# Fused two-layer attention on one core: the causal mask of the row scores added by VectorE instead of TensorE, a rebuilt prologue, and new orders on every engine

## The chip, the cores and the metric

The kernel runs on one core of a Trainium2 chip, in one launch. The core has TensorE (PE; its weight loads are the separate row PEld), VectorE (DVE), ScalarE (ACT), GpSimd (POOL) and SyncE (SP), which here issues every transfer. The metric is the device time of the launch in microseconds.

## The reference

32 sequences of 256 tokens and 256 channels go through two layers. Only the part that the change touches needs to be seen in full:

```
qkv = x @ w_attn + b_attn;  16 heads of 16 channels
w  = where(causal, q k^T / 4, -1e5)           # 256 x 256 per head
a_self = softmax(w) v @ w_o + b_o
kv = ctx @ w_attn[:, D:] + b_attn[D:]         # 77 context tokens
a_cross = softmax(q ck^T / 4 + pad_mask) cv @ w_o + b_o
n = LN(x + (a_self + a_cross) / 2)
h = LN(n + gelu(n @ w_fc + b_fc) @ w_m + b_m)
out = h' + relu(h' @ W1^T + b1) @ W2^T + b2,  h' = h + softmax(h ctx^T / 16) ctx
```

## The kernel before

**Stages.** `body(age)` is written once per engine and run for i = 0 to 37. `do(a, step)` in it handles sequence i - a, so each engine works on up to six sequences at once in an order written out by hand, and semaphores alone tie the engines together. In the steady state one pass of the body is one sequence's worth of work: one period. An engine never takes a step early: it waits at the first one whose input or buffer is missing.

**The attention of one sequence.** `project` gives q, k and the context's k in PSUM. ScalarE (`project_high`, L737), VectorE (`project_rest`, L941), ScalarE (`project_mid`, L743) and GpSimd (`project_low`, L1133) split them into three bf16 parts, and SP copies the parts into `stack`, the operand of the score matmuls: 102 rows by 16 heads by 589 columns, one buffer for even and one for odd sequences. `stack_high` issues a small copy of the padding mask (L292) and five copies of the high part (L287), `stack_middle` three copies, `stack_lowest` two. A copy is 128.0, 166.5 or 294.5 KB, 883.5 KB for the high part, 589 for the middle one and 294.5 for the low one. `stack_high` starts with

```
wait(sp, t_ready, T_BANKS * (s.n - 1))
```

because the buffer is free only when the last of the 20 numerator tiles of sequence n - 2 has been computed from it.

**Row scores and maxima.** `row_scores(s, m)`, m = 0 to 17, computes scores with queries on the partitions, for the softmax maxima alone. Tiles 0 to 7 hold two heads of the upper 128 queries (L462), 8 to 11 four heads of the lower 128 (L469), 12 to 17 the context scores (L475). A causal tile starts with a mask matmul, identity times a bf16 tile of 0 and -1e30 (L458 for tiles 0 to 7, L466 for 8 to 11), and the scores accumulate on it. `row_max` (VectorE, L971) reduces each tile. `max_transposes` (PE, L484) turns the maxima round, `max_high` (ScalarE) and `max_low` (VectorE, L977) split them in two parts, `mTh` and `mTl`, and SP's `max_rows` (L283) copies these into two pairs of rows of `stack`, so that the second score matmul subtracts the maximum by itself.

**Numerators.** `numerators(s, q, n)`, four quads q of five tiles n (PE, L498, L501, L505), computes the scores again with keys on the partitions; `exps` (L780) writes the exponentials to `pf`; GpSimd clears what lies above the diagonal (L1143) and splits off a low part (L1149), and `products` (PE, L529) multiplies by the values. The first numerator tile of a sequence, `numerators(s, 0, 0)`, waits for both copies of `max_rows`:

```
if q == 0 and n == 0:
    pe.wait_ge(max_in[s.par], 32 * (s.half + 1))
```

The last one, `numerators(s, 3, 4)` (L505), is what `stack_high` of sequence n + 2 waits for.

**The rest.** `norm`, `add_parts` (VectorE), output projection (L559), two layer norms, an MLP of `up` (L576), gelu (L812) and `down` (L588), four of each per sequence, and the second layer (L604, L613, L621, L631, L641).

**PSUM.** Six banks are shared by a table `TURNS` that lists for each bank its users in PE's order. Before PE writes a bank, `take` waits until the user before has been read. Numerator and row-score tiles share banks 0 to 2.

**SP's body** before is: `max_rows` (age 3), `stack_middle` (2), `stack_lowest` (2), `load_tokens` (3), `load_context` (4), `store` (6), `load_x` (0), `stack_high` (1). Read along the queue, the order per period is high part, maxima, middle and low part. The ages differ from PE's by one because SP's pass i runs while PE is in pass i - 1.

**Prologue.** VectorE clears the mask rows of both `stack` buffers (L908, L909) and parts of `pf` before anything else; SP waits for it and writes eight rows of ones (L325) and the padding mask, then issues 14 other loads (L337, 3.1 MB), and only then the first `stack_high`. The bias of the output projection is folded in pass 1.

## Time and profile before

| | us |
|---|---|
| median of 3 runs (lowest, highest) | 1526.33 (1523.25, 1526.35) |
| the profiled execution, its own time | 1525.86 |
| its span, first to last instruction | 1524.1 |
| mean granted TensorE clock | 0.974 |

The span is what the rows below are placed in; 1.8 us of the execution lie around it. Times in rows are us from the start of the span, "xN" counts instructions, and an f32 matmul of the kernel shows as two records. Square brackets at the end of a timeline row give the engine's idle time before it and what ended it.

### The profile page before, as it was taken

Reading aid. Unit: us, or ns where it says so; the run is one execution under the profiler, and the core shown is the slowest. Engines: PE = TensorE matmul, PEld = TensorE weight load, DVE = VectorE, ACT = ScalarE, POOL = GpSimd, SP = SyncE. Lnnn points to the kernel's source line nnn. Section 1 sums busy time; section 2 is a strip of 40 time slices with the busy share of each in tenths; the row PEclk is TensorE's granted clock in tenths of the full one; section 3 lists DMA queues with packets and bytes.
Section 4 is the critical chain, followed back from the end, with each engine's and each line's share of the span. In section 5 each row is a group of like instructions: output and inputs, shape, how many; then the busy total and the mean of one; then the engine's idle time right before and its main releaser. Section 6 shows DMA issues by size and latency. Waiting matters only on the chain.

```text
span 1524.1 us, 35216 instructions
## 1 busy us (share of the span) xinstructions
PE 1435.7 (94%) x13893; PEld 1249.8 (82%) x13956; DVE 970.4 (64%) x2260; ACT 938.1 (62%) x1921; POOL 1012.1 (66%) x556
## 2 busy tenths in 40 slices
PE   3368999999999999999999999999999999999987
PEld 2257888888888888888888888888888888888875
DVE  6256666667766666776666677766666776666641
ACT  1145666666676666667666666666666667666652
POOL 1067776668767666786676668767666776776750
PEclk7688999999999999999999999999999999999998
DMA  2676566644645665455456644645665455556000
GB/s 84 103 75 71 60 62 75 77 59 60 76 64 59 68 77 65 64 66 70 60 61 77 75 59 61 76 61 64 66 77 63 63 69 68 62 61 68 20 20 14
DMA packets 111363, 98.39 MB, mean 65 GB/s; under 512 B 11008, under 2 KB 89824, under 8 KB 110944
## 3 DMA queue, kind: packets, MB, share of 16 engines
q1 hardware_dynamic: 111200, 96.15, 51.5%
q8 instruction: 111, 1.82, 0.6%
q14 instruction: 52, 0.43, 0.1%
HBM read 28.72 MB, written 8.40 MB: 24 GB/s over the span
## 4 chain that ended last, share of the span: by engine, by line
PE 89%; DVE 2%; DMA 2%; issue 2%; SPq 1%; POOL 1%; ACT 1%; ACTq 0%; DVEq 0%; POOLq 0%
PE bank L588 15%; PE bank L576 14%; PE bank L423 9%; PE o_bank L529 8%; PE bank L462 4%; PE bank L631 4%; PE bank L435 4%; PE bank L498 4%; PE bank L505 3%; PE bank L559 3%; PE bank L641 3%; PE bank L545 3%; PE bank L469 2%; PE bank L475 2%; PE bank L458 2%; PE bank L439 2%
## 5 line engine op out<-in xcount | busy, mean ns | idle before, releaser
L1149 POOL TENSOR_TENSOR pf<-pf 128x2560 f16<-128x2560 f32 x128 | 570.5, 4457 | 90.5 <-ACT pf L780 86.7
L780 ACT ACTIVATE pf<-bank 128x512 f32<-128x512 f32 (+1 forms) x640 | 351.1, 598 | 104.9 <-PE bank L498 97.0
L971 DVE TENSOR_REDUCE mx<-bank 128x2 f32<-128x512 f32 (+3 forms) x576 | 357.2, 649 | 89.9 <-PE bank L462 39.2
L1143 POOL TENSOR_SCALAR_AFFINE_SELECT pf<-pf 128x1024 f32<-128x1024 f32 x128 | 140.0, 1094 | 281.9 <-ACT pf L780 281.9
L576 PE MATMUL bank<-nT,wfc 128*128 128x256 f32 x1024 | 246.7, 384 | 0.0
L588 PE MATMUL bank<-wm,hid 128*128 128x256 f32 x1024 | 244.0, 381 | 0.2 <-ACT hid L812 0.2
L812 ACT ACTIVATE hid<-bank,bfc 128x256 f32<-128x256 f32 x256 | 107.3, 470 | 211.9 <-PE bank L576 211.5
L588 PEld LDWEIGHTS bank<-wm,hid 128*128 128x128 f32 x1024 | 187.3, 190 | 22.8 <-ACT hid L812 0.6
L576 PEld LDWEIGHTS bank<-nT,wfc 128*128 128x128 f32 x1024 | 187.0, 190 | 22.0 <-ACT p L828 0.2
L529 PE MATMUL o_bank<-vp,pf 128*128 128x49 bf16 (+1 forms) x5120 | 168.0, 185 | 2.0 <-POOL pf L1149 2.0
L529 PEld LDWEIGHTS o_bank<-vp,pf 128*128 128x128 bf16 (+3 forms) x5120 | 159.8, 97 | 9.5 <-POOL pf L1149 3.0
L991 DVE TENSOR_TENSOR tmp<-o_bank,rden 128x192 f32<-128x192 f32 x512 | 147.7, 354 | 4.4
L737 ACT ACTIVATE qk_p<-bank,bqk 128x256 bf16<-128x256 f32 (+1 forms) x192 | 71.7, 431 | 121.3 <-PE bank L423 99.7
L423 PE MATMUL bank<-xTs,wqk 128*128 128x256 f32 x512 | 129.4, 397 | 6.1 <-DMA cTs<-in_ctx_chan 5.5
L941 DVE SCALAR_TENSOR_TENSOR qk_r<-bank,bqk,qk_p 128x256 f32<-128x256 f32 (+1 forms) x192 | 71.8, 417 | 91.8 <-ACT qk_p L737 91.7
L999 DVE TENSOR_REDUCE att<-tmp 128x128 f32<-128x768 f32 x128 | 121.4, 948 | 2.2
L423 PEld LDWEIGHTS bank<-xTs,wqk 128*128 128x128 f32 x512 | 96.1, 198 | 18.0 <-DMA bqk<-in_b_qk 5.5
L1016 DVE TENSOR_TENSOR y<-bank,nb 128x512 f32<-128x512 f32 x32 | 22.1, 692 | 137.8 <-PE bank L588 137.8
L498 PE MATMUL bank<-stack 102*128 102x256 bf16 x512 | 93.2, 274 | 13.6 <-issue 8.7
L462 PE MATMUL bank<-stack 98*128 98x256 bf16 x512 | 100.7, 278 | 0.0
L1133 POOL TENSOR_TENSOR qk_p<-qk_r,qk_p 128x1178 bf16<-128x1178 f32 x32 | 72.6, 2267 | 38.0 <-ACT qk_p L743 29.6
L458 PE MATMUL bank<-causal,identb 128*128 128x256 bf16 x256 | 71.1, 278 | 26.8 <-DMA stack<-qk_p 25.8
(102 smaller groups left out, 2432.3 us busy)
## 6 DMA issues: line engine op xcount, KB each, us to landing
stack<-qk_p SPq DMA_DIRECT2D x128, 166.5 KB, 9.2
stack<-qk_p SPq DMA_DIRECT2D x64, 294.5 KB, 5.3
stack<-qk_p SPq DMA_DIRECT2D x128, 128.0 KB, 8.4
xTs<-in_x_chan SPq DMA_DIRECT2D x32, 256.0 KB, 2.6
xt<-in_x_tok SPq DMA_DIRECT2D x32, 256.0 KB, 9.2
out<-o_sb SPq DMA_DIRECT2D x32, 256.0 KB, 2.0
cTs<-in_ctx_chan SPq DMA_DIRECT2D x32, 77.0 KB, 2.6
ct<-in_ctx_tok SPq DMA_DIRECT2D x32, 77.0 KB
```

Source lines behind the costliest of these rows:

```text
L423: mm = nc.tensor.matmul(dst[:, g * width:(g + 1) * width], wqk[:, k, which, g, :], src[s.par][:, k, :], start=g == 0 and k == 0, stop=k == ...
L462: mm = nc.tensor.matmul(o[:, a, :], st[0:R, h, COL_Q + P:COL_Q + S], st[0:R, h, COL_K:COL_K + S], start=False, stop=a == 1, skip_group_che ...
L498: mm = nc.tensor.matmul(t[:, e * S:(e + 1) * S], st[0:ROWS, h, COL_K:COL_K + P], st[0:ROWS, h, COL_Q:COL_Q + S], start=first, stop=last, s ...
L529: mm = nc.tensor.matmul(ob[:, qb, u * HV:(u + 1) * HV], w, vp[s.par][0:rows, blk, QH * q + h4, :], start=first, stop=False, skip_group_che ...
L576: mm = nc.tensor.matmul(dst[:, e * S:(e + 1) * S], wfc[:, k, f * P:(f + 1) * P], nT[:, k, :], start=e == 0 and k == 0, stop=k == KC - 1, s ...
L588: mm = nc.tensor.matmul(dst[:, t * D:(t + 1) * D], hid[:, f, t * P:(t + 1) * P], wm[:, f, :], start=f == 0 and t == 0, stop=f == FC - 1, s ...
L780: nc.scalar.activation(dst, src, ACT.Exp, scale=HD ** -0.5).then_inc(t_done, 1)
L971: v.tensor_reduce(dst, src, AX_X, ALU.max, negate=True).then_inc(s_done, 1)
L991: ins = v.tensor_tensor(tmp[:, t, :, :, e, :], src.rearrange("p h (d k) -> p h d k", k=V_PARTS), rb, ALU.mult)
L999: v.tensor_reduce(att[:, :, q * QH * HD:(q + 1) * QH * HD], tmp[:, :, :, :, :, :].rearrange("p t h d e k -> p t (h d) (e k)"), AX_X, ALU.a ...
L1143: g.affine_select(out=d, in_=d, compare_op=ALU.is_ge, fill=0.0, base=0, pattern=[[0, 2 * QH], [1, P]], channel_multiplier=-1).then_inc(cau ...
L1149: g.tensor_tensor(low(pf[q][:, :]), pf[q][:, :], high(pf[q][:, :]), ALU.subtract).then_inc(pl_ready, 1)
```

## The change

**The mask.** The 12 mask matmuls per sequence are gone, and with them `identb`. A new step `mask_rows(s, m)`, m = 0 to 11, adds the mask tile to the scores in PSUM on VectorE, in place, and `row_max` of these tiles waits for it by a new semaphore `s_masked`:

```diff
                 if m < 8:
                     o = t[:, :].rearrange("p (a c) -> p a c", a=2)
-                    nc.tensor.matmul(o[:, :, P:S], identb[:, :], causal[:, 0:2, :], start=True, stop=False,
-                                     skip_group_check=True)
...
+            def mask_rows(s, m):
+                if s.n == 0 and m == 0:
+                    dve.wait_ge(const_pool, N_CONST_POOL)
+                dve.wait_ge(s_ready, S_BANKS * s.n + m + 1)
+                t = at("row", m)
+                if m < 8:
+                    o, later = t[:, :].rearrange("p (a c) -> p a c", a=2)[:, :, P:S], causal[:, 0:2, :]
+                else:
+                    o, later = t[:, :].rearrange("p (a c) -> p a c", a=4), causal[:, :, :]
+                v.tensor_tensor(o, o, later, ALU.add).then_inc(s_masked, 1)
...
             def row_max(s, m):
-                dve.wait_ge(s_ready, S_BANKS * s.n + m + 1)
+                if m < 12:
+                    dve.wait_ge(s_masked, 12 * s.n + m + 1)
+                else:
+                    dve.wait_ge(s_ready, S_BANKS * s.n + m + 1)
```

**SP's order.** `stack_middle` and `stack_lowest` get the same wait for the numerators of sequence n - 2 as `stack_high`, and the steps stand in another order and at other ages:

```diff
             def stack_middle(s):
+                wait(sp, t_ready, T_BANKS * (s.n - 1))
                 sp.wait_ge(qk_mid, s.n + 1)
                 spread(s, 1, PLACES[1], stack_mid)
 
             def stack_lowest(s):
+                wait(sp, t_ready, T_BANKS * (s.n - 1))
                 sp.wait_ge(qk_low, s.n + 1)
                 spread(s, 2, PLACES[2], stack_low)
+                if s.n == 0:
+                    constant_rows()
+                    other_weights()
...
-                do(3, max_rows)
-                do(2, stack_middle)
-                do(2, stack_lowest)
-                do(3, load_tokens)
-                do(4, load_context)
+                do(0, load_x)
+                do(1, stack_middle)
+                do(1, stack_high)
+                do(2, max_rows)
+                do(1, stack_lowest)
+                do(3, load_context)
+                do(2, load_tokens)
                 do(6, store)
-                do(0, load_x)
-                do(1, stack_high)
```

On SP's queue (`stack<-qk_p` are the copies of q and k parts, 16x8x1178 the one of 294.5 KB, `stack<-mTh` and `stack<-mTl` the maxima) one steady period before reads:

```order
L292 DMA stack<-mask_scratch 2x16x77
L287 DMA stack<-qk_p 16x8x1178
L287 DMA stack<-qk_p 16x16x256 x2
L287 DMA stack<-qk_p 16x16x333 x2
L283 DMA stack<-mTh 2x16x256
L283 DMA stack<-mTl 2x16x256
L287 DMA stack<-qk_p 16x8x1178
L287 DMA stack<-qk_p 16x16x256
L287 DMA stack<-qk_p 16x16x333
L287 DMA stack<-qk_p 16x16x256
L287 DMA stack<-qk_p 16x16x333
L272 DMA xt<-in_x_tok 128x512
```

and of the changed kernel, from the same wait for the numerators on:

```order
L288 DMA stack<-qk_p 16x8x1178
L288 DMA stack<-qk_p 16x16x256
L288 DMA stack<-qk_p 16x16x333
L298 DMA stack<-mask_scratch 2x16x77
L288 DMA stack<-qk_p 16x8x1178
L288 DMA stack<-qk_p 16x16x256 x2
L288 DMA stack<-qk_p 16x16x333 x2
L284 DMA stack<-mTh 2x16x256
L284 DMA stack<-mTl 2x16x256
L288 DMA stack<-qk_p 16x16x256
L288 DMA stack<-qk_p 16x16x333
```

The three copies of the middle part now stand ahead of the high part and the maxima; the two of the low part stand behind the maxima as before.

**PE's order.** Around the turn of a pass before (L435 the values, L484 `max_transposes`, L588 `down`, L576 `up`, L498 the first numerators):

```order
L435 MATMUL bank<-wv,xTs 128x256 x4
L484 MATMUL o_bank<-ident,mx 72x128 x2
L588 MATMUL bank<-wm,hid 128x256 x4
L576 MATMUL bank<-nT,wfc 128x256 x4
L588 MATMUL bank<-wm,hid 128x256 x4
L498 MATMUL bank<-stack 128x256 x4
```

and now (L461, L510, then `project` L440, `down` L612, `products2` L645, and the first numerators L526):

```order
L461 MATMUL bank<-wv,xTs 128x256 x4
L510 MATMUL o_bank<-ident,mx 72x128 x2
L440 MATMUL bank<-xTs,wqk 128x256 x4
L612 MATMUL bank<-wm,hid 128x256 x4
L645 MATMUL bank<-p2T,ct 128x256 x2
L526 MATMUL bank<-stack 128x256 x4
```

Between the maxima and the first numerators stood three MLP steps; now it is two steps of that size and `products2`. The last numerators of a pass stood ahead of `up` 0 and now stand behind it; row scores 0 to 9 stand earlier in the pass, beside the numerators of the first two quads. `up` 3 and `down` 1 moved from age 4 to age 3, and `p2_transposes` from age 5 to 4. ScalarE, VectorE and GpSimd have orders that go with it, and `TURNS` hands the banks round accordingly. On VectorE, at the first row scores of a pass (L961 is `project_rest`, L976 `value_rest`, L988 `mask_rows`, L1007 `row_max`):

```order
L988 TENSOR_TENSOR bank<-bank,causal 128x2x128
L1007 TENSOR_REDUCE mx<-bank 128x2
L988 TENSOR_TENSOR bank<-bank,causal 128x2x128
L961 SCALAR_TENSOR_TENSOR qk_r<-bank,bqk,qk_p 128x77 x2
L1007 TENSOR_REDUCE mx<-bank 128x2
L976 TENSOR_TENSOR v_r<-bank,vp 77x256
L988 TENSOR_TENSOR bank<-bank,causal 128x2x128
L961 SCALAR_TENSOR_TENSOR qk_r<-bank,bqk,qk_p 128x256 x2
L1007 TENSOR_REDUCE mx<-bank 128x2
```

Before, four `row_max` in a row stood there with nothing between; now each has a mask step ahead of it.

**The prologue.** VectorE now clears one of the four mask-row blocks, GpSimd the other three and `pf`, after it has halved `w_o`. SP loads the padding mask second and writes it out as soon as it is scaled. The rows of ones (`constant_rows`) and the 14 other loads (`other_weights`) are issued behind `stack_lowest` of sequence 0. The row scores no longer wait for the rows of ones; the first numerators do. The waits for the other weights stand at their first users, and the bias of the output projection is folded in pass 0 (PE in `o_bank`, VectorE in `output_bias`).

## Rows read from the trace of the kernel before

**Rows 1.** Busy us by window: PE, PEld, DVE, ACT, POOL; clock, DMA share, GB/s.

```profile
600.00:800.00 200.00, 199.54 (x1944) 175.96 (x1952) 133.47 (x316) 134.40 (x278) 142.63 (x78) 1.00 0.56 66
```

**Rows 2.** Timeline of PE over one period: start, us, line, tiles.

```profile
603.28 0.60 PE L498 MATMUL bank<-stack 102*128 102x256 bf16 x4
...
614.44 0.27 PE L458 MATMUL bank<-causal,identb 128*128 128x256 bf16 x1
614.55 0.39 PE L462 MATMUL bank<-stack 98*128 98x256 bf16 x2
...
628.28 0.38 PE L466 MATMUL bank<-causal,identb 128*128 128x512 bf16 x1
628.50 0.39 PE L469 MATMUL bank<-stack 98*128 98x128 bf16 x4
628.73 0.38 PE L505 MATMUL bank<-stack 102*77 102x256 bf16 x2
...
645.58 1.89 PE L588 MATMUL bank<-wm,hid 128*128 128x256 f32 x8
647.30 0.60 PE L498 MATMUL bank<-stack 102*128 102x256 bf16 x4
```

**Rows 3.** Timeline of SP in the same period.

```profile
629.14 0.26 SPq L292 DMA_DIRECT2D stack<-mask_scratch  x1
629.45 3.60 SPq L287 DMA_DIRECT2D stack<-qk_p  x5
...
643.42 0.66 SPq L283 DMA_DIRECT2D stack<-mTl  x1
```

**Rows 4.** The window in which the high part of that period moves.

```profile
631.00:640.00 9.00, 8.94 (x139) 7.98 (x137) 7.90 (x20) 4.53 (x7) 9.00 (x5) 1.00 1.04 97
```

**Rows 5.** Timeline of SP at the start, sequences 0 and 1.

```profile
74.91 3.23 SPq L287 DMA_DIRECT2D stack<-qk_p  x5
82.22 0.64 SPq L283 DMA_DIRECT2D stack<-mTl  x1
...
110.61 3.21 SPq L287 DMA_DIRECT2D stack<-qk_p  x5
121.31 0.66 SPq L283 DMA_DIRECT2D stack<-mTl  x1
```

**Rows 6.** Timeline of PE: first numerators of sequences 0 and 1.

```profile
89.77 1.01 PE L498 MATMUL bank<-stack 102*128 102x256 bf16 x4 [8.74 <-issue]
...
124.13 0.61 PE L498 MATMUL bank<-stack 102*128 102x256 bf16 x4 [3.96 <-DMA stack<-mTl]
```

**Rows 7.** Windows round a wait of PE in the start-up.

```profile
131.99:135.30 3.31, 1.26 (x13) 1.04 (x11) 2.25 (x8) 1.34 (x3) 2.31 (x4) 1.00 0.71 122
135.40:138.70 3.30, 3.30 (x28) 2.77 (x27) 1.61 (x4) 1.69 (x5) 3.30 (x1) 0.50 0.00 0
```

**Rows 8.** Timeline of DVE: operations nearest to the added kind.

```profile
600.20 0.69 DVE L951 TENSOR_TENSOR v_r<-bank,vp 128x512 f32<-128x512 f32 x1 [1.08 <-ACT vp L751]
609.72 0.88 DVE L941 SCALAR_TENSOR_TENSOR qk_r<-bank,bqk,qk_p 128x256 f32<-128x256 f32 x2 [1.85 <-ACT qk_p L737]
```

**Rows 9.** Timeline, all engines, of the prologue.

```profile
26.75 2.07 DVE L941 SCALAR_TENSOR_TENSOR qk_r<-bank,bqk,qk_p 128x256 f32<-128x256 f32 x6
...
33.40 0.34 SPq L337 DMA_DIRECT2D wfc<-in_w_fc  x1
...
40.59 8.04 SPq L287 DMA_DIRECT2D stack<-qk_p  x10
...
47.05 0.72 POOL L1127 TENSOR_TENSOR be1b<-be1b,bmb 128x256 f32<-128x256 f32 x1 [8.13 <-DMA bmb<-in_b_m]
...
63.95 0.37 PE L458 MATMUL bank<-causal,identb 128*128 128x256 bf16 x1 [23.79 <-DMA stack<-qk_p]
```

**Rows 10.** Timeline of PE: first numerators of sequences 3 and 31.

```profile
207.10 0.60 PE L498 MATMUL bank<-stack 102*128 102x256 bf16 x4
...
1434.43 0.60 PE L498 MATMUL bank<-stack 102*128 102x256 bf16 x4
```

More of the change, by code:

```diff
@@ L425, in project, with bias_fold @@
                 mm.then_inc(qk_ready, 1)
+                if s.n == 0 and step == 2:
+                    bias_fold()
+            def bias_fold():
+                pe.wait_ge(bvb_ready, 1)
+                pe.wait_ge(wo_ready, 1)
+                for k in range(KC):
+                    mm = nc.tensor.matmul(ob[:, 1, 0:D], bvb[:, k, :], wo[:, k, :], start=k == 0, stop=k == KC - 1)
+                mm.then_inc(bo_psum, 1)
             def values(s, step):
@@ L532, in products @@
                 mm.then_inc(pv_ready, 1)
-            def bias_fold():
-                pe.wait_ge(bvb_ready, 1)
-                pe.wait_ge(wo_ready, 1)
-                for k in range(KC):
-                    mm = nc.tensor.matmul(bank[5][:, 0:D], bvb[:, k, :], wo[:, k, :], start=k == 0, stop=k == KC - 1)
-                mm.then_inc(bo_psum, 1)
-                pe.wait_ge(bo_ready, 1)
             def transposes(src, dst):
@@ L568, in up @@
             def up(s, j):
+                if s.n == 0 and j == 0:
+                    pe.wait_ge(w_in, 16 * N_LOADS)
                 if j == 0:
@@ L649, in do @@
                         step(s, *args)
-                do(4, down, 1)
-                do(4, up, 3)
+                do(0, project, 0)
                 do(4, down, 2)
+                do(5, products2)
                 do(2, numerators, 0, 0)
@@ L657, in body @@
                 do(2, numerators, 0, 2)
-                do(5, p2_transposes)
                 do(3, att_transposes)
@@ L661, in body @@
                 do(2, numerators, 0, 4)
-                do(0, project, 0)
+                do(1, values, 1)
                 do(2, numerators, 1, 0)
-                do(5, products2)
                 do(2, numerators, 1, 1)
+                do(1, row_scores, 0)
+                do(0, project, 1)
+                do(1, row_scores, 1)
+                do(0, project, 2)
                 do(2, numerators, 1, 2)
+                do(2, numerators, 1, 3)
+                do(1, row_scores, 2)
                 do(3, output_projection)
-                do(2, numerators, 1, 3)
@@ L771, in exps @@
                 src = at("num", 5 * q + n)
+                if s.n == 0 and n == 3:
+                    act.wait_ge(pool_clear, 4 + q)
                 if n < 2:
@@ L943, in project_rest @@
                                            ALU.add, ALU.subtract).then_inc(qk_rest, 1)
+                if s.n == 0 and step == 2:
+                    output_bias()
             def value_rest(s, step):
@@ L1164, in n_scale @@
             def n_scale(s):
+                if s.n == 0:
+                    add_biases()
                 pool.wait_ge(n_ready, 2 * s.n + 2)
```

301 lines of the change are left out of this document (165 added, 136 removed).

## The prediction

> **What bounds the kernel now.** I read the windows of a steady stretch first: PE works 199.54 of 200 us at the full granted clock, VectorE 133.47, ScalarE 134.40, GpSimd 142.63 [rows 1]. So in the steady state PE is the bound, and a TensorE instruction taken out is worth its full pitch, until something else ends last. The timeline of PE then gives the period, from the first numerators of one sequence to those of the next: 603.28 to 647.30, 44.02 us [rows 2]. From the first numerators of sequence 0 at 89.77 [rows 6] the span reads 34.4 us to those of sequence 1 (124.13), 83.0 to those of sequence 3 (207.10), 27 periods of 44.02 or a hair more, one shorter period of 38.8, and 89.7 from 1434.43 to the end [rows 6, 10]. The 89.77 ahead of it are start-up, with PE waiting 23.79 us for the first copies into `stack` [rows 9].
>
> The timeline of SP tells the second thing to watch. When the last numerators (PE, 628.73) are through, SP issues the high part, from 629.14 on; at 631 to 640 the DMA engines are full (share 1.04, 97 GB/s), and 9 us at 97 GB/s are 873 of the part's 905 thousand bytes (883.5 KB), so it is through soon after 640 [rows 2 to 4]. The second copy of the maxima is issued at 643.42, behind nothing, and PE's first numerators at 647.30 did not wait for it. At the start they did: the high part issued at 110.61 and the maxima at 121.31 released PE at 124.13, after 3.96 us idle; the high part of 74.91 and the maxima of 82.22, queued behind it, released PE only at 89.77 [rows 5, 6]. So there is a chain beside PE's: last numerators, copies into `stack`, maxima behind them in the same queue, first numerators. Now it is hidden with little to spare.
>
> **The change, part by part.**
>
> Mask matmuls. A mask matmul of tiles 0 to 7 takes 614.44 to 614.55, 0.11 us of PE, one of tiles 8 to 11 takes 628.28 to 628.50, 0.22 [rows 2] (the 0.27 and 0.38 beside them are latency, pipelined away). Eight and four of them are 1.76 us per sequence: the period that PE needs falls from 44.02 to 42.26. All else that PE does per sequence is the same, in another order.
>
> VectorE. No row shows an add in place in PSUM. The nearest are PSUM operations into SBUF: 0.88 for two of 256 columns, 0.44 each, and 0.69 for one of 512 [rows 8]. Eight and four are 6.3 us per sequence; nothing suggests less than that by more than an overlap of 0.1 each, and twice the price would be 12.6. VectorE works 133.47 of 200, so 29.4 per period; with 6.3 it is 35.7 of some 43.9, 81%. Taken at 6.3 it is hidden beside PE, at 12.6 VectorE would be at 42.0, the bound itself. I take the nearest row. What it can cost is in places: behind the residual and its statistics stand mask 3, mask 4, maximum 3, maximum 4, and PE wants bank 1 again some 3 us after row scores 4. By the durations there is next to no slack; I put 0 to 0.5 us per period on it and 0 in the sum.
>
> The stretch from the last to the next first numerators. From first to last numerators PE takes 25.45 us now (603.28 to 628.73) and 18.57 from there to the next first ones (628.73 to 647.30) [rows 2]. A step of eight records such as `down` takes 1.72 (645.58 to 647.30), and I price the moved steps by it: `products2` has half the records; the bf16 ones by the 0.11 and 0.22 of above. In the new order the first stretch loses `project` 0 (1.73), `products2` (0.87), `p2_transposes` (0.22), row scores 9 (0.44) and nine masks (1.10), and gains `up` 0 (1.73): 22.8. The second is then 42.26 less 22.8, 19.4 us.
>
> The copies in that stretch. Before, it held the high part and the maxima. Now the middle part comes first: 589 KB more, which is 603 thousand bytes, at the 97 GB/s of [rows 4] 6.2 us. The old chain from the first of these issues to PE's start is 13.5 us where the maxima were issued just as the high part ended (110.61 to 124.13), and 14.9 where they waited in the queue behind it and another group followed them (74.91 to 89.77) [rows 5, 6]. With 0.4 from the start of the last numerators to the issue [rows 2, 3] and 0.2 for the mask copy, now in the middle, the new chain is 0.4 + 13.5 + 6.2 + 0.2 = 20.3 at the least and 0.4 + 14.9 + 6.2 = 21.5 at the most. PE arrives after 19.4. So PE will wait 0.9 to 2.1 us before every first numerators, where it waited for nothing. The maxima are issued about 15.7 us after the last numerators, when some 3 us of copies are ahead of them, which is the second case, but only two small copies follow instead of five: I take 1.6. The period is 42.26 + 1.6 = 43.9.
>
> By the Trainium skill (DMA: Bandwidth & Descriptors, "Why a DMA increments its semaphore by 16 and not by 1", and "Queues, rings and completion order") a copy with two rows at its slowest dimension runs on two of the 16 engines only, and each engine takes its descriptors in ring order. By that rule the maxima wait for those two engines' share of the nine copies ahead and no more; as each copy of q and k has 16 rows and loads all engines alike, the rule gives the same chain. No row here shows single engines.
>
> The low part (294.5 KB, 3.1 us at 97 GB/s) lands some 3.5 us behind the maxima; row scores 0, which need it, come 4.6 us after the first numerators: hidden, with 1 us to spare. Token and context loads stand behind it and have a period's time.
>
> Start-up. VectorE's first rests of the projections ran at 26.75 because all the clears stood ahead of them [rows 9]. Now one of the four big ones is left, and ScalarE's high parts come last instead; I estimate the rests at 12, so that with their 2.1 us and the middle part behind them the first copies are issued at about 15. The ten copies then took 23.4 from issue to PE (40.59 to 63.95) [rows 9], so row scores 0 start near 38, not at 63.95. GpSimd's clears delay `project_low` of sequence 0; no row has them, but up to 30 us they stay behind the copies already in the queue (15 + 15.5, nine of them at 97 GB/s). Half of the gain is given back: the 14 weight loads, 13.6 us from the first issue to GpSimd's start on the last (33.40 to 47.05) [rows 9], and the rows of ones now stand between this and sequence 1's copies: about 38 + 12 = 50, + 15.5 + 3 for the maxima, and PE's first numerators are at about 69 in place of 89.77.
>
> The rest. The next three intervals now hold the longer chain: 20.8 + 21, then 43 and 43.5 as more stages fill, 127 in place of 117.3. 27 periods of 43.9 are 1185. The last interval has no copies: 38.8 less 1.8, 37.0. In the tail the MLP steps ahead of the last sequence are two fewer at 1.73 [rows 2] (645.58 to 647.30): 89.7 less 3, 86.7.
>
> Sum: 69 + 127 + 1185 + 37.0 + 86.7 = 1504.7, against 1524.1 for the span. The execution was 1.8 longer than the span, and the median 0.5 above this execution: **1507 us**.
>
> **The rivals.**
>
> *Hidden after all.* If the copies move 10% faster than in [rows 4] when nine stand in the queue, PE never waits and the period is 42.3: 69 + 117 + 1142 + 37.0 + 86.7 = 1451.7, so 1453.5 with the 1.8. For it: PE's 99.8% [rows 1], at which every us counts. Against: the share of 1.04 says the engines are full already, and the shortest chain seen still leaves 0.9.
>
> *The clock falls (the slow side).* In the start-up PE worked only 1.26 of 3.31 us from 131.99 on, waiting for copies, and then the granted clock was 0.50, 1.2 GHz, from 135.4 to 138.7, with PE busy all through it [rows 7]. 3.4 us at half clock give back 1.7 us of work less, in the stretch where PE is the bound. A wait of 1.6 per period may be too short for that, one of 2.0 is not. If the wait is 2.0 and most periods pay, 1.3 on average, the period is 45.6: 69 + 128 + 1231 + 37.0 + 86.7 + 1.8 = 1553.5. It decides from a period of 44.6 on ((1524.1 - 319.7) / 27), that is a wait of about 1.8 with the clock falling in half of the periods.
>
> *VectorE late.* If the adds cost up to double, or bank 1 comes back late, 0.5 to 1 us per period come on top of the wait: 44.4 to 44.9, 1520 to 1533. For it: 81% busy and a maximum that now waits for its add; against: ScalarE and VectorE catch up while PE waits for the copies.
>
> **How the numbers follow.** The forecast's case (wait 0.9 to 1.8, clock held) has 42%, from 1487 (0.9) to 1512 (1.8); the hidden chain 12%; the clock 32%; VectorE late 14%, half of it above the old time. A measurement of this kernel tells about 0.2%, 3 us, from no change: faster 0.55, same 0.08, slower 0.37. The range leaves out the hidden chain and the worst of the clock: 1472 to 1560; the likeliest case alone is 1487 to 1520.
>
> **What would show it.** Right: PE idle once per period, 0.9 to 2.1 us, before the first numerators (L526), ended by a copy of `mTh` or `mTl`; DMA windows full for some 15 us after the last numerators and still full when the maxima are issued; a period of 43.5 to 44.2; first numerators of sequence 0 at 65 to 73; VectorE near 36 us per period. Wrong: PE without waits and a period of 42.3 (the copies moved faster); a granted clock of 0.50 in the steady state; waits of PE for `mx` at the row scores (VectorE late). Most at risk is the size of the wait, since 0.4 us of it are 11 us of the time, then the clock.

## The result, and the profile after

| | kernel before | changed kernel |
|---|---|---|
| median (lowest, highest), us | 1526.34 (1523.25, 1528.99) | 1470.17 (1466.40, 1471.84) |
| span of the profiled execution | 1524.1 | 1470.1 |
| mean granted TensorE clock | 0.974 | 0.973 |

The ratio is 0.9629, 95% interval 0.9603 to 0.9655: 56 us, 3.7% faster. The prediction said 1507.0 with a range of 1472 to 1560. The direction was right, the size was not: the time is 36.8 us below the forecast and 1.8 below the range.

**The steady state.** Busy us by window (PE, PEld, DVE, ACT, POOL), clock, DMA share and GB/s; the first row is the stretch of [rows 1], the second one period:

```profile
600.00:800.00 200.00, 199.92 (x2012) 176.51 (x2010) 161.36 (x387) 136.74 (x281) 145.62 (x82) 1.00 0.58 73
617.40:659.70 42.30, 42.30 (x426) 37.40 (x425) 34.40 (x83) 29.29 (x60) 31.38 (x17) 1.00 0.54 70
```

PE works 199.92 of 200 us. It was to wait once per period; here it never stops. VectorE has gone from 133.47 to 161.36, and is still 38.6 us short of the window. The waits of PE from the first numerators of sequence 3 (194.48) to those of sequence 30 (1337.46), us in total, times, longest:

```profile
PE bank L526 <- DMA stack<-mTl: 1.6, 2, 1.2
PE bank L645 <- DVE v_r L973: 0.7, 1, 0.7
```

The first of these is the predicted wait: 1.6 us not per period but in all 27 together.

**One period, along the chain that the prediction spoke of.** Timeline of PE (answers to [rows 2]):

```profile
617.42 0.60 PE L526 MATMUL bank<-stack 102*128 102x256 bf16 x4
...
640.06 0.38 PE L533 MATMUL bank<-stack 102*77 102x256 bf16 x2
...
655.14 0.38 PE L510 MATMUL o_bank<-ident,mx 128*72 128x128 f32 x2
...
659.68 0.49 PE L526 MATMUL bank<-stack 102*128 102x256 bf16 x3
```

Timeline of ScalarE, VectorE and SP in the same period (answers to [rows 3]):

```profile
640.48 1.90 SPq L288 DMA_DIRECT2D stack<-qk_p  x3
642.42 0.48 SPq L298 DMA_DIRECT2D stack<-mask_scratch  x1
642.95 3.52 SPq L288 DMA_DIRECT2D stack<-qk_p  x5
...
655.56 0.37 ACT L786 ACTIVATE mTh<-o_bank 32x256 bf16<-32x256 f32 x1 [1.32 <-PE o_bank L510]
655.95 0.67 SPq L284 DMA_DIRECT2D stack<-mTh  x1
655.96 0.41 DVE L1013 TENSOR_TENSOR mTl<-o_bank,mTh 32x256 bf16<-32x256 f32 x1 [1.95 <-ACT mTh L786]
656.67 0.63 SPq L284 DMA_DIRECT2D stack<-mTl  x1
```

Windows of that stretch (answer to [rows 4]):

```profile
642.00:656.00 14.00, 14.00 (x172) 12.43 (x171) 11.12 (x26) 6.26 (x15) 11.94 (x6) 1.00 1.17 106
656.00:658.00 2.00, 2.00 (x11) 1.76 (x10) 1.83 (x3) 0.87 (x2) 0.00 (x0) 1.00 0.12 17
```

Read these together. The first to last numerators take 22.64 us, the last to the next first 19.62: PE's own order is as predicted (22.8 and 19.4). When SP issues the maxima, few bytes are left to move (share 0.12 from 656 to 658). The second copy of the maxima, `mTl`, is issued 16.2 us after the first copy of q and k, because PE's transposes at 655.14 and two short steps on ScalarE and VectorE make the maxima then; PE starts 3.0 us after the issue of `mTl`.

The following table gives means in us, worked out from the moments at which the copies' semaphores were raised in each trace (26 periods, for the period itself 27). The first three columns count from the issue of the first copy of q and k; "copies landed" is the last of those that stand ahead of the maxima. It is the measure for the experiments too:

| kernel | copies landed | `mTl` issued | `mTl` landed | issue of `mTl` to its landing | period |
|---|---|---|---|---|---|
| before | 11.30 | 13.96 | 16.74 | 2.78 | 44.03 |
| changed | 17.61 | 16.19 | 18.99 | 2.80 | 42.33 |
| changed + 96 KB | 18.21 | 16.20 | 19.57 | 3.37 | 42.84 |
| changed + 128 KB | 19.01 | 16.19 | 20.90 | 4.71 | 44.38 |
| changed + 256 KB | 21.16 | 16.19 | 23.10 | 6.91 | 47.81 |

The first two rows hold the main reading. Before, the copies had landed 2.7 us ahead of the issue of `mTl`. The middle part put ahead of them makes the copies land 6.3 us later, but `mTl` lands only 2.25 us later, and 2.2 of these are its own later issue. So the time to the maxima isn't one sum of copies and then maxima. In the changed kernel `mTl` lands 2.5 to 2.8 us after its issue in 20 of the 26 periods, as before, and 3.1 to 4.3 us after it in the other six.

**VectorE.** The group of the adds, with busy us and mean ns of one, and an add of either size:

```profile
L988 DVE TENSOR_TENSOR bank<-bank,causal 128x256 f32<-128x256 f32 (+1 forms) x384 | 192.9, 518 | 62.1 <-PE bank L489 58.6 <-PE bank L495 3.4
```

```profile
622.44 0.43 DVE L988 TENSOR_TENSOR bank<-bank,causal 128x256 f32<-128x256 f32 x1 [0.43 <-PE bank L489]
...
640.27 0.69 DVE L988 TENSOR_TENSOR bank<-bank,causal 128x512 f32<-128x512 f32 x1
```

**Start and end.** Timeline of SP and PE, the first copies and the first numerators of sequences 0, 1 and 31 (answers to [rows 5, 6, 9, 10]), and one wait of the tail:

```profile
19.65 2.00 SPq L288 DMA_DIRECT2D stack<-qk_p  x3
...
42.16 0.63 PE L489 MATMUL bank<-stack 98*128 98x256 bf16 x2
...
69.50 0.61 PE L526 MATMUL bank<-stack 102*128 102x256 bf16 x4 [2.37 <-DMA stack<-mTl]
...
110.61 1.03 PE L526 MATMUL bank<-stack 102*128 102x256 bf16 x4 [5.52 <-DMA stack<-mTl]
...
1379.19 0.61 PE L526 MATMUL bank<-stack 102*128 102x256 bf16 x4 [1.15 <-DMA stack<-mTl]
...
1447.89 1.11 PE L567 MATMUL bank<-ident,nhat 128*128 128x128 f32 x4 [4.30 <-ACT nhat L820]
```

The span, piece by piece:

| piece | predicted | measured |
|---|---|---|
| to the first numerators | 69 | 69.5 |
| sequences 0 to 3 | 127 | 125.0 |
| 27 periods | 1185 (43.9 each) | 1143.0 (42.33 each) |
| last interval | 37.0 | 41.7 |
| tail | 86.7 | 90.9 |
| sum | 1504.7 | 1470.1 |

### The profile page after: what moved, and what is told of

It reads as the page before. It is cut to its first block, busy times and chain, and to the rows that moved or that the text cites. A ratio compares the mean times of both kernels' runs of the same rounds, so it can differ in the third digit from the quotient of the medians.

```text
span 1470.1 us, 34964 instructions
## 1 busy us (share of the span) xinstructions
PE 1392.6 (95%) x13572; PEld 1213.0 (83%) x13572; DVE 1112.2 (76%) x2638; ACT 941.3 (64%) x1921; POOL 1024.1 (70%) x561
## 4 chain that ended last, share of the span: by engine, by line
PE 89%; DVE 4%; DMA 3%; ACT 1%; issue 1%; POOL 1%; SPq 1%; DVEq 0%; ACTq 0%; POOLq 0%
PE bank L600 15%; PE bank L612 14%; PE o_bank L559 9%; PE bank L440 8%; PE bank L461 4%; PE bank L655 4%; PE bank L526 4%; PE bank L665 4%; PE bank L533 4%; PE bank L489 4%; PE bank L581 4%; PE bank L567 3%; PE bank L501 3%; DMA stack<-mTl 2%; PE bank L465 2%; PE bank L529 2%
## 5 line engine op out<-in xcount | busy, mean ns | idle before, releaser
L1007 DVE TENSOR_REDUCE mx<-bank 128x2 f32<-128x512 f32 (+3 forms) x576 | 362.9, 650 | 19.6 <-PE bank L501 16.0
L612 PE MATMUL bank<-wm,hid 128*128 128x256 f32 x1024 | 245.4, 383 | 0.0
L988 DVE TENSOR_TENSOR bank<-bank,causal 128x256 f32<-128x256 f32 (+1 forms) x384 | 192.9, 518 | 62.1 <-PE bank L489 58.6
L612 PEld LDWEIGHTS bank<-wm,hid 128*128 128x128 f32 x1024 | 187.2, 190 | 22.1
L559 PE MATMUL o_bank<-vp,pf 128*128 128x49 bf16 (+1 forms) x5120 | 163.6, 185 | 0.9 <-POOL pf L1202 0.9
L559 PEld LDWEIGHTS o_bank<-vp,pf 128*128 128x128 bf16 (+3 forms) x5120 | 155.0, 97 | 4.3 <-POOL pf L1202 1.5
L440 PE MATMUL bank<-xTs,wqk 128*128 128x256 f32 x512 | 123.5, 385 | 7.5 <-DMA cTs<-in_ctx_chan 7.5
L961 DVE SCALAR_TENSOR_TENSOR qk_r<-bank,bqk,qk_p 128x256 f32<-128x256 f32 (+1 forms) x192 | 71.7, 416 | 53.5 <-ACT qk_p L758 53.5
L440 PEld LDWEIGHTS bank<-xTs,wqk 128*128 128x128 f32 x512 | 94.1, 194 | 18.8 <-issue 7.5
L526 PE MATMUL bank<-stack 102*128 102x256 bf16 x512 | 89.7, 277 | 13.4 <-DMA stack<-mTl 10.9
L489 PE MATMUL bank<-stack 98*128 98x256 bf16 x512 | 93.8, 275 | 4.4 <-DVE mx L1007 3.6
L1206 POOL TENSOR_TENSOR rstd<-ve,half_pow 128x2 f32<-128x2 f32 x64 | 44.7, 699 | 72.9 <-DVE nmu L1064 72.9
L533 PE MATMUL bank<-stack 102*77 102x256 bf16 x512 | 89.4, 275 | 3.5 <-DVE mx L1007 2.3
## 6 DMA issues: line engine op xcount, KB each, us to landing
stack<-qk_p SPq DMA_DIRECT2D x64, 294.5 KB, 5.0
```

What stands on the lines that cost most here:

```text
L440: mm = nc.tensor.matmul(dst[:, g * width:(g + 1) * width], wqk[:, k, which, g, :], src[s.par][:, k, :], start=g == 0 and k == 0, stop=k == ...
L489: mm = nc.tensor.matmul(o[:, a, :], st[0:R, h, COL_Q + P:COL_Q + S], st[0:R, h, COL_K:COL_K + S], start=a == 0, stop=a == 1, skip_group_ch ...
L526: mm = nc.tensor.matmul(t[:, e * S:(e + 1) * S], st[0:ROWS, h, COL_K:COL_K + P], st[0:ROWS, h, COL_Q:COL_Q + S], start=first, stop=last, s ...
L533: mm = nc.tensor.matmul(t[0:SE, e * S:(e + 1) * S], st[0:ROWS, h, COL_C:COLS], st[0:ROWS, h, COL_Q:COL_Q + S], start=first, stop=last, ski ...
L559: mm = nc.tensor.matmul(ob[:, qb, u * HV:(u + 1) * HV], w, vp[s.par][0:rows, blk, QH * q + h4, :], start=first, stop=False, skip_group_che ...
L612: mm = nc.tensor.matmul(dst[:, t * D:(t + 1) * D], hid[:, f, t * P:(t + 1) * P], wm[:, f, :], start=f == 0 and t == 0, stop=f == FC - 1, s ...
```

## The experiments

Every kernel was timed against the kernel before, in four groups. Its median was 1526.94 beside the middle part behind the maxima, one and two 128 KB copies more, and the mask back on PE; 1526.18 beside the add alone, no mask, the add twice, and the maxima in ScalarE's queue; 1526.61 beside the changed kernel once more, the moved start-up, and the low part behind `mTl`; 1526.50 beside the 96 KB copy.

### The order of SP's queue

The middle part put back behind the maxima:

```diff
-                do(1, stack_middle)
                 do(1, stack_high)
                 do(2, max_rows)
+                do(1, stack_middle)
                 do(1, stack_lowest)
```

> The changed kernel with one line moved: stack_middle stands behind max_rows on SP's queue, as before the change, so the maxima have only the high part ahead of them. If the copies in the queue are what the period hangs on, the maxima now land some 5 us early and the row scores, which stand at 4.6 us after the first numerators, wait instead: in the kernel before, the middle and low part were through 13.3 us after the maxima were issued, and row scores 0 come about 8.4 us after it. So PE waits about 5 us per period, the period is near 47.3 and the time 1600 us or more, with the clock falling on top. If the place of the middle part is of no weight because the queue has slack, the time stays within 5 us of 1470.

Measured: 1699.03 (1698.08 to 1700.09), ratio 1.1122 (1.1103 to 1.1140). The wait of PE stands at the row scores, in each of the 27 periods (all of PE's waits from sequence 3 to 30):

```profile
PE bank L489 <- DMA stack<-qk_p: 138.8, 27, 5.5
PE bank L645 <- DVE v_r L973: 0.7, 1, 0.7
PE bank L526 <- DMA stack<-mTl: 0.3, 1, 0.3
```

5.1 us per period. The new PE order begins the row scores 4.6 us after the first numerators (664.27, 659.68 in the changed kernel), so it needs the middle part ahead of the maxima. The period is 50.06, 7.7 more than in the changed kernel: the wait and about 2.6 for a clock that was granted at half for some 6.8 us after each (mean clock 0.918 in place of 0.973).

### How much room the chain of copies has

One or two more copies of the high part of q (128 KB each) into a buffer that nothing reads, ahead of the middle part, from the third sequence on:

```diff
             def stack_middle(s):
                 wait(sp, t_ready, T_BANKS * (s.n - 1))
+                if s.n > 2:
+                    sp.wait_ge(spare_in, 16 * len(spares))
+                for j in range(1 if s.n >= 2 else 0):
+                    sp.dma_start(spare[j * HD:(j + 1) * HD, :, :], qk_p[:, 0, :, COL_Q:COL_K]).then_inc(spare_in, 16)
```

> The changed kernel with one more copy of 128 KB per sequence, ahead of the middle part, to a tile that nobody reads. It lengthens the chain from the last numerators over the copies to the maxima by about 1.4 us and adds nothing else. If that chain is as long as PE's own work (0.0 to 0.3 us of slack in the trace after), PE waits about 1.2 us per period before the first numerators: 30 periods, 1500 to 1510 us. If the chain has more slack than the trace shows (the maxima, on two of the engines only, pass what is ahead of them), the time stays at 1470 to 1475.

> As the kernel with one more copy, with two. The chain is 2.8 us longer. Without the clock PE waits 2.6 us per period: 1545 to 1555 us. If waits of this length make the granted clock fall, as after the waits in the start-up, the steady windows show 0.50 and the period grows by up to 1.7 us more: 1560 to 1600. If the queue has slack, under 1500.

Measured: one copy 1532.99 (1527.93 to 1544.73), ratio 1.0052 (1.0028 to 1.0075); two copies 1636.77 (1631.30 to 1638.60), ratio 1.0710 (1.0689 to 1.0731). PE's waits, sequence 3 to 30, with one and with two copies:

```profile
PE bank L535 <- DMA stack<-mTl: 47.3, 27, 3.2
```

```profile
PE bank L535 <- DMA stack<-mTl: 107.0, 28, 4.8
```

With one copy more PE waits before 27 of the 28 first numerators (sequence 3 to 30), 1.75 us on average, with two before all, 3.8 us. One 128 KB copy costs the whole gain of the change: the period goes from 42.33 to 44.38. Both came out above what was expected, one copy by 23 us (1510 at most). The chain to the maxima grew by 1.9 and by 2.2 us (18.99, 20.90, 23.10), where 97 GB/s would give 1.35 each. The first copy itself kept to that: the copies landed 1.4 us later. The other 0.5 is that `mTl` now lands 1.9 us behind them, and not 1.4. The second made them land 2.15 us later. The rest of the two periods is the clock.

The clock in the two cases, by a window over the wait and one behind it. With two copies, wait 3.8 us:

```profile
585.05:588.70 3.65, 0.00 (x1) 0.00 (x0) 0.27 (x1) 0.84 (x2) 0.00 (x0) 1.00 1.18 127
588.80:592.10 3.30, 3.27 (x10) 2.64 (x11) 1.10 (x3) 2.37 (x3) 0.00 (x0) 0.50 0.41 125
```

With one copy, wait 1.5:

```profile
637.93:639.40 1.47, 0.00 (x0) 0.00 (x0) 1.00 (x3) 0.37 (x2) 0.00 (x0) 1.00 0.91 99
639.50:642.90 3.40, 3.40 (x25) 3.04 (x26) 1.43 (x4) 2.98 (x5) 0.05 (x1) 1.00 0.85 193
```

PE idle for 3.8 us on average was followed by 3.4 us or more at 1.2 GHz 27 times of 28 (47.81 = 42.3 + 3.8 + 1.7 for the clock). With waits of 1.75 on average a half clock followed 6 times of 28 only. The six waits ahead of it were 1.9 to 3.2 us long; seven others of 1.9 to 3.1 us were followed by the full clock.

Then three quarters of the copy (12 of 16 heads, 96 KB), meant to give just the wait that the prediction had taken:

```diff
-                    sp.dma_start(spare[j * HD:(j + 1) * HD, :, :], qk_p[:, 0, :, COL_Q:COL_K]).then_inc(spare_in, 16)
+                    sp.dma_start(spare[j * HD:(j + 1) * HD, 0:12, :], qk_p[0:96, 0, :, COL_Q:COL_K]).then_inc(spare_in, 16)
```

> The changed kernel with an extra copy of 96 KB (12 of 16 heads of q) per sequence ahead of the middle part, from the third sequence on: three quarters of the copy that gave a wait of 2.05 us per period and 1533.0. It should give PE the wait that the prediction had taken, and so show what the rest of its sum was worth. By the slope of the run with the whole copy the chain grows by 1.5 us, of which 0 to 0.3 are slack: a wait of 1.2 to 1.6, a period of 43.5 to 43.9, and 1502 to 1514, near the 1507 predicted. By bytes at 97 GB/s it grows by 1.0 only: 1485 to 1500. If a wait of this size already brings the clock down in most periods (the rival called the clock falls): 1525 or more.

Measured: 1486.90 (1484.14 to 1492.47), ratio 0.9747 (0.9727 to 0.9767). The main expectation, 1502 to 1514, missed. The one by bytes, 1485 to 1500, holds in the time, but the chain grew by less than its 1.0 us. PE's waits, sequence 3 to 30:

```profile
PE bank L535 <- DMA stack<-mTl: 13.9, 10, 2.8
```

0.5 us per period, and in most periods next to none. The landing of `mTl` moved by 0.6 us (18.99 to 19.57 in the table), and so did that of the copies ahead (17.61 to 18.21). Why 96 KB cost them only 0.6 is open, and this run by itself can't tell a sum from a maximum; the first two rows of the table can. The time to PE's start is the later of two things: the copies ahead being through, and the maxima's own way (`mTl` issued 16.2 us after the first copy, landed 2.8 later). In the changed kernel the second one ends last in most periods, and PE, which starts 19.3 us after the first issue by its own order, has 0.3 us of room. With 96 KB the two are about level, with 128 KB the copies decide: `mTl` lands 1.9 us behind the last of them, with one copy more and with two.

### The maxima in a queue of their own

On top of the one 128 KB copy, the two copies of the maxima are issued by ScalarE:

```diff
-                do(2, max_rows)        # SP
+                do(1, max_rows)        # ScalarE, behind value_high 0
```

> The kernel with one more copy of q per sequence ahead of the middle part (it took 1533.0, PE waited about 2.0 us for mTl in each period), with one change: the two copies of the maxima are issued by ScalarE, in its own queue, not by SP behind the copies of q and k. If what makes them late is their place in SP's queue (they landed 1.9 us after the last copy ahead of them, 4.6 us after their own issue, against 2.7 where the queue was nearly empty), most of the wait goes: 1473 to 1490. If what makes them late is that the DMA engines are full whatever queue a copy stands in, the wait stays: 1520 to 1535.

Measured: 1673.85 (1670.55 to 1675.35), ratio 1.0973 (1.0953 to 1.0992). Slower by 141 us than with the maxima in SP's queue, outside both expectations. There is a reason that I had missed: in SP's queue the maxima also hold back the low part. Now SP issued it at once behind the high part, seven copies in a row (L285), and the maxima, issued by ScalarE at 644.56 and 645.22, released PE at 653.02:

```profile
632.20 10.41 SPq L285 DMA_DIRECT2D stack<-qk_p  x7
...
644.56 0.62 ACTq L881 DMA_DIRECT2D stack<-mTh  x1
645.22 0.62 ACTq L881 DMA_DIRECT2D stack<-mTl  x1
...
653.02 0.97 PE L528 MATMUL bank<-stack 102*128 102x256 bf16 x4 [4.58 <-DMA stack<-mTl]
```

To take that away, the low part waits until `mTl` is made:

```diff
             def stack_lowest(s):
                 wait(sp, t_ready, T_BANKS * (s.n - 1))
+                wait(sp, mt_low, s.n)
```

> As the run with the maxima in ScalarE's queue and one more copy (1673.9 us), but SP issues the low part only when mTl is made, so that no copy is issued ahead of the maxima that was not ahead of them in the run with one more copy in SP's queue (1533.0). If the 1673.9 came from the low part, whose two copies went ahead of the maxima, the time falls back to 1520 to 1540 (the same engines, so the same wait of some 2 us) or, if their own queue lets the maxima past the copies of q and k, to 1475 to 1500. If it came from ScalarE's queue itself, it stays above 1600.

Measured: 1627.64 (1625.87 to 1634.04), ratio 1.0668 (1.0644 to 1.0693). Of the 141 us, 46 came from the low part's head start. The rest stays: `mTl`, issued at 633.41, released PE at 640.74, and its mean time from issue to landing is 6.7 us against 4.7 in SP's queue. By its time it is the case "it stays above 1600", but it doesn't isolate ScalarE's queue: the low part's first copy went out 0.2 us ahead of `mTl`, where in SP's queue it stands behind it, so the run does not show what an empty second queue would do. The run before it shows that a second queue did not let the maxima past copies under way: the low part was issued 3.2 us and more ahead of `mTl` in SP's queue, and `mTl` landed 0.6 to 1.7 us behind it in each of the 26 periods. Here `mTl` landed 0.9 us ahead of the low part on average, and 4.0 behind the last copy of the high part.

The Trainium skill (DMA: Bandwidth & Descriptors, "Queues, rings and completion order") says that a DMA's semaphore write lands only after every earlier write from the same DMA engine, across its queues. That fits both runs; no run here shows single engines.

### The mask and the orders apart

The orders and the start-up of the changed kernel with the mask matmuls back on PE and no adds:

```diff
+                    nc.tensor.matmul(o[:, :, P:S], identb[:, :], causal[:, 0:2, :], start=True, stop=False,
+                                     skip_group_check=True)
...
-                do(1, mask_rows, 0)
```

> The changed kernel with the twelve mask matmuls back on TensorE and no add on VectorE: new orders and new prologue alone. If the whole gain of the steady state is the 1.76 us of PE work, the period is 44.0 and the time 1518 to 1525, since the prologue's 20 us are given back at the first intervals and the end. If the new orders gain something by themselves, it is under 1515; if they cost something that the missing masks hide, over 1530.

Measured: 1512.62 (1510.52 to 1514.84), ratio 0.9904 (0.9889 to 0.9918). Windows as in [rows 1]:

```profile
600.00:800.00 200.00, 200.00 (x2041) 175.29 (x2039) 134.16 (x317) 133.49 (x273) 148.92 (x80) 1.00 0.53 65
```

The period is 43.99, that of the kernel before (44.03). The new orders and the start-up are worth 14.3 us, all of it at the start: the first numerators come at 70.0 in place of 89.8, of which sequences 0 to 3 give back 4.0, the last interval 2.6 and the tail 1.6. The time lies in the range meant for orders that gain something by themselves, but the period shows no such gain; less of the prologue's 20 us was given back than expected. From here to the changed kernel the mask's move brings some 42 us more.

The other way round, the kernel before with its old orders, and the mask added by VectorE right ahead of each maximum:

```diff
             def row_max(s, m):
-                dve.wait_ge(s_ready, S_BANKS * s.n + m + 1)
+                if m < 12:
+                    mask_rows(s, m)
+                    dve.wait_ge(s_masked, 12 * s.n + m + 1)
```

> The kernel before with its old orders, its old SP queue and its old start-up; only the mask is moved: the mask matmuls are gone and VectorE adds the mask in place right ahead of each maximum (0.43 and 0.69 us, read in the changed kernel). Theory (the saving is PE's 1.76 us per sequence, and the new orders are only what pays for it elsewhere): the old chain of copies had slack (PE did not wait at 647.30), so most of 31 x 1.76 = 55 us comes: 1470 to 1490. Rival (the old order of VectorE cannot take the adds, its maxima come late, PE waits for banks): 1500 to 1526. In this second case the new orders are what makes the saving possible, although with the mask matmuls they gained only 14 us.

Measured: 1651.57 (1647.62 to 1651.93), ratio 1.0830 (1.0812 to 1.0848). That is 125 us slower than before, far beyond both expectations. A stretch of one period in the kernel before:

```profile
616.00:641.00 25.00, 24.89 (x322) 22.09 (x323) 20.73 (x49) 16.66 (x36) 21.38 (x10) 1.00 0.47 63
```

and with the adds:

```profile
602.00:616.00 14.00, 14.00 (x86) 12.14 (x85) 6.94 (x19) 9.80 (x19) 7.65 (x6) 1.00 0.92 96
616.00:643.00 27.00, 23.18 (x308) 19.74 (x307) 25.51 (x57) 17.11 (x35) 21.62 (x11) 1.00 0.43 58
643.00:649.50 6.50, 6.50 (x41) 5.70 (x37) 2.76 (x9) 2.64 (x6) 2.24 (x2) 1.00 0.01 3
```

Over the whole period of 47.5 us VectorE works 35.21, only 74%. But in the old order all row scores stand in one stretch. There VectorE already had 20.73 of 25 us, and the twelve adds make it 25.51 of 27, with PE waiting for `mx` five times in it, 3.6 us together, the longest this one:

```profile
639.53 0.32 PE L472 MATMUL bank<-stack 98*128 98x77 bf16 x4 [1.80 <-DVE mx L983]
```

In the stretches of 14 and 6.5 us beside it, VectorE is half busy or less. The new order takes row scores 0 to 9 out of this stretch and puts them among the numerators; with that, 34.40 of 42.3 us are harmless. So neither part alone does it: the mask's move costs 125 us in the old orders and saves 42 in the new. On average the period with the adds is 47.75, 5.5 more than PE's work without the mask needs (42.27); what the five waits leave of that I have not placed. Nor was the place of the row scores changed apart from the other new orders, so that it is this place which counts is argued from the windows.

### What the adds cost beside PE

The changed kernel without any causal mask in the row scores, and the changed kernel with each add done twice:

```diff
-                do(1, mask_rows, 0)
```

```diff
+                v.tensor_tensor(o, o, later, ALU.add).then_inc(s_again, 1)
+                dve.wait_ge(s_again, 12 * s.n + m + 1)
                 v.tensor_tensor(o, o, later, ALU.add).then_inc(s_masked, 1)
```

> The changed kernel without any causal mask in the row scores: VectorE's twelve adds per sequence are left out, the maxima are taken over unmasked scores (the computation is changed by that), all else is as in the changed kernel. Theory (the adds are wholly hidden beside PE): within 3 us of the changed kernel, 1467 to 1471. Rival (the adds still cost some tenths of a us per sequence through late maxima): 1455 to 1465.

> The changed kernel with each mask add done twice (the mask value is added a second time; the causal scores stay excluded): VectorE has 6.0 us more per sequence, 34.2 + 6.0 = 40.2 of the 42.3 of a period, 95%. If only the sum of its work counts, it stays under PE: 1470 to 1475. If the places count (a maximum that waits for two adds, a bank that comes back late, as in the rival called VectorE late), the period becomes 43 to 44.5: 1490 to 1535.

Measured: without adds 1464.45 (1463.59 to 1464.48), ratio 0.9601 (0.9587 to 0.9615); twice 1572.29 (1570.98 to 1573.47), ratio 1.0309 (1.0294 to 1.0325). Without the adds the period is 42.31, with them 42.33: in the steady state they cost nothing, and the 3 to 6 us lie in the first three intervals (119.1, against 125.0 and, in the repeated run of the changed kernel, 121.7) and the last (39.8 in place of 41.7). So the time is just inside the range of the rival that named late maxima, but what that rival said, a cost in every period, isn't there. Twice, VectorE's windows and PE's waits (sequence 3 to 30) are:

```profile
600.00:800.00 200.00, 190.05 (x1849) 161.71 (x1845) 174.59 (x410) 124.35 (x255) 135.91 (x74) 1.00 0.55 66
```

```profile
PE bank L502 <- DVE mx L1010: 39.5, 54, 1.1
PE bank L534 <- DVE mx L1010: 10.3, 54, 0.2
PE bank L490 <- DVE mx L1010: 7.5, 27, 0.3
```

The period is 45.46, 3.13 more, and PE waits for maxima five times in it, 2.1 us together; the rest of the 3.13 I have not placed. VectorE has 40 us of work against PE's 42.3, so by sums alone it would still be hidden. The rival called VectorE late is real at twice the adds; at their measured price its point is not reached, and where between the two it lies was not measured.

### The start-up

VectorE's spread of the value bias (`bvb`, 4.12 us at 12.25, shown under the name of a buffer it shares) and GpSimd's later clears moved behind the first projections' parts, the other weights loaded ahead of the rows of ones; beside it the changed kernel once more:

```diff
             def output_bias():
+                dve.wait_ge(wo_in, 48)
+                for k in range(KC):
+                    ins = v.tensor_scalar(bvb[:, k, :], zeros[:, :], bvs[:, k:k + 1], None, ALU.add)
+                ins.then_inc(bvb_ready, 1)
...
             def project_low(s):
...
+                if s.n == 0:
+                    other_clears()
```

> The changed kernel once more, unchanged, as the measure for the two beside it: 1467 to 1473.

> The changed kernel with three steps of its start-up moved: VectorE's spread of the value bias (4.12 us at 12.25) goes behind the rests of the projections of sequence 0, GpSimd's clears of the second stack and of pf (4.54, 3.56 and 3.98 us from 11.68 on) go behind its first low part, and the other weights are loaded ahead of the rows of ones. The first copies of q and k are then issued about 4 us earlier (at 15.5 in place of 19.65), and with them row scores 0 and the first numerators. Theory (start-up is on the path, so is what stands ahead of these copies): 1463 to 1467. Rival (the first numerators wait for the second stack, for the weights or for the maxima anyway): no change, within 2 us.

Measured: the changed kernel 1467.89 (1465.73 to 1468.61), ratio 0.9609 (0.9595 to 0.9624); with the moved start-up 1465.95 (1463.78 to 1468.96), ratio 0.9603 (0.9584 to 0.9622). No difference that can be told. In the profiled executions the first copies went out at 17.27 and 18.64, the first numerators stood at 67.96 and 68.24. The 1.4 us are lost on the way: sequence 1's copies were issued at 48.02 and 48.45, the second copy of the maxima at 65.16 and 65.50. The copies went out 1.4 us earlier and not 4, and the time fits both expectations, so the run doesn't decide between them; which wait swallowed the 1.4 us I have not traced. No version here that computes the same beats the changed kernel by a measurable amount.

## Why the prediction missed

**Right.** The mask matmuls were worth their full pitch: 1.76 us forecast, and the period went from 44.03 to 42.33. The run with the mask back on PE has 43.99, so the 1.7 are the mask's alone. VectorE's adds in place cost what the nearest rows said (0.43 and 0.69, 6.0 us per sequence; 6.3 forecast), VectorE is at 81% as said, and the adds are hidden. The two stretches of PE's period came within 0.2 us, and the first numerators of sequence 0 stand at 69.5 for 69. This last one is in part luck: the first copies were issued at 19.65 and not at 15, row scores 0 stood at 42.16 and not near 38, and yet sequence 1's copies, which stand ahead of the maxima, went out at 49.49 for 50.

**The step that failed** is the size of the chain of copies, and with it the wait: "the new chain is [...] 20.3 at the least and [...] 21.5 at the most", "I take 1.6". The interval from the last to the next first numerators is 19.62 us and next to none of it is waiting. 27 times 1.57 us are 42 of the error; the pieces at the ends took back 7.

What was wrong is the form of the sum. I took 13.5 us, the time from the first issue to PE's start in the start-up of before [rows 5, 6], and added 6.2 for the middle part. The 6.2 were right: the copies landed 6.3 us later (11.30 to 17.61 in the table). But the 13.5 us weren't all copying: `mTl` was issued 10.7 us after the first copy because it was made then, and PE's start followed 2.8 later. Adding the middle part to all of it lengthens the maxima's own way too, which the copies don't touch as long as they land first. Behind the last copy the sum leaves what the two cases of the start-up had there, 2.1 us (the copies landed at 122.0, PE started at 124.13) and 3.3 (86.5 and 89.77). In the changed kernel `mTl` is issued 1.4 us before the last copy has landed, and lands 1.4 behind it. In the steady state of before there was even idle time to fill: `mTl` was issued 2.7 us after the last copy had landed. The right form is the later of "maxima issued, and 2.8 us" (16.2 + 2.8 = 19.0) and "copies landed, and 1.4 to 1.9 us" (17.6 + 1.4 = 19.0 as measured here; 1.9 is what the runs with 128 and 256 KB more have, and why it differs is open). PE's own order gives 19.3, counted from the same issue. So the three are nearly level, and it is a close thing that the copies don't end last. The trace of before had the numbers for it: the high part was through soon after 640, as the prediction itself says, and `mTl` went out at 643.42, behind nothing.

The rate was not at fault. The prediction's 97 GB/s is the mean of a window whose last microsecond moved next to nothing; without it the window has 108, and the 14 us of the changed kernel have 106. Inside the window the rate was 212 GB/s while the copy with rows of 2356 bytes moved alone, and 96 over rows of 512 and 666 bytes. Windows of the kernel before:

```profile
631.00:639.00 8.00, 7.94 (x134) 7.11 (x132) 6.90 (x17) 4.53 (x7) 8.00 (x5) 1.00 1.16 108
631.00:632.00 1.00, 0.94 (x33) 0.88 (x31) 0.27 (x1) 0.98 (x2) 1.00 (x1) 1.00 1.15 212
633.00:638.00 5.00, 5.00 (x68) 4.40 (x68) 4.70 (x11) 2.56 (x5) 5.00 (x4) 1.00 1.25 96
```

One slip beside it: the three intervals after the first numerators, 20.8 + 21, 43 and 43.5, add up to 128.3, not to 127.

**The rivals.** "Hidden after all" is what happened; it had 12%, with a copy rate 10% higher as its only condition. That condition did not come true, so it was right for another reason than its own: the overlap above. Its 1453.5 was 17 us too low because I gave it shorter pieces at the ends: sequences 0 to 3 took 125.0 (I put 117 there), the last interval 41.7 (37.0), the tail 90.9 (86.7). The last two I had taken from before and shortened, as if PE's work alone set them, though few engines overlap there; in the tail the longest wait is 4.30 us for ScalarE's `nhat`. "The clock falls" never arose in the steady state, and I had made too much of it: waits of 1.75 us on average were followed by the lower clock 6 times of 28, where I had said that 2.0 is not too short for it. Waits of 3.8 did it 27 times of 28. "VectorE late" came with the adds done twice and with the adds in the old orders, and not here.

**How close it was.** The warning in the forecast, that 0.4 us of wait are 11 us of time, was right in kind. One more 128 KB copy per sequence turned the gain into a loss of 0.5%, 63 us. What was wrong was on which side of that edge the kernel stands.

## What to carry to other kernels

The chain beside the bound engine was a maximum over its branches here, not a sum: before adding a new transfer to a measured chain, find out in the trace how long the queue stood idle in it, and what the last small transfer was itself waiting for. Work moved to an engine that is 67% busy on average can still cost nearly its full length (6.0 us of adds made the period 5.5 longer in the old orders): read that engine's load in the stretch where the work must stand, and change the order so that the load is spread before moving it. Two edits that belong together can't be priced one by one: here one of them alone lost 8.3%, the other alone won 1.0%, and both won 3.7%.

## What was not expected of the hardware

- A two-row copy of 16 KB took 2.8 us from issue to landing where no copies were ahead of it (the kernel before), and 4.7 and 6.9 behind copies under way (128 and 256 KB more). Issued from another engine's queue, with the low part beside or ahead of it in SP's, it took 6.7 and 7.8.
- The second extra copy of 128 KB in rows of 512 bytes made the copies land 2.15 us later, 60 GB/s; the mix with rows of 666 and 2356 bytes ran at 106, and a copy with rows of 2356 bytes alone at 212.
- PE idle for 1.75 us on average was followed by the lower clock 6 times of 28, idle for 3.8 27 times; a stretch at 1.2 GHz was mostly 3.4 us long then, and 6.8 after 25 of 27 waits of 5.1.
- The kernel before was also PE-bound with 12 mask matmuls of 0.11 and 0.22 us each. Moving them to VectorE in that order made it 8% slower.
